# Audio tower, expert layers: gates repeated over partitions by DMA, first expert layer in float32

### Which function is being tuned?

```python
h = relu(x @ sW1 + sb1); h = relu(h @ sW2 + sb2); shared = h @ sW3 + sb3
h = relu(einsum('baf,efh->ebah', x, eW1) + eb1)        # 4 experts, 64 -> 128
h = relu(einsum('ebah,ehg->ebag', h, eW2) + eb2)       # 128 -> 64
o = einsum('ebag,ego->ebao', h, eW3) + eb3             # 64 -> 64
# gates: softmax of x @ gW + gb, the two largest kept and normalised again
out = shared + sum over experts of gate * o
```

### What does the change do?

The spreading products and the bank G go. ScalarE copies the turned gates once more in full float32 into `full`, and the sync engine's queue issues eight DMAs for each unit, each of which writes one row of `full` into 64 partitions of a tile in SBUF, also called G. VectorE's step zg reads the second layer's product straight from PSUM and does the relu and the gate in one instruction: the larger of product and minus bias, times gate. What that leaves out, gate times bias through the third layer, is added to the bias matrix `third`, which is worked out once. The bias product's high and low parts become one product, with the gates' parts repeated in the rows of gT. The first expert layer becomes a float32 product of 64 rows for each of the two token groups; steps `ww0` to `ww3` issue two of these one behind the other, one in each half of the rows. PLAN has a new order and the step that empties three of the banks is on VectorE. The weights are prepared earlier, in slots of the stage before.

```diff
 PLAN = [
+    ("empty_s0", 0), ("empty_w0", 0), ("z0", 0), ("empty_s1", 0), ("root1", 3), ("centre2", 1), ("z1", 0),
+    ("z3", 0), ("gT", 0), ("square2", 1), ("empty_w4", 0), ("var2", 1), ("empty_w7", 0), ("empty_w2", 0),
+    ("scale2", 1), ("turn2", 1), ("zg0", 0), ("square1", 3), ("z2", 0), ("y1", 0), ("empty_w5", 0), ("empty_w6", 0),
+    ("logits", 1), ("y2", 0), ("zg1", 0), ("xs", 1), ("zg2", 0), ("turn1", 2), ("exp1", 1), ("y_rows", 0),
+    ("zg3", 0), ("ct", 2), ("split_gates", 2), ("scale1", 2), ("lg", 1), ("t", 1), ("empty_t", 1), ("exp2", 1),
+    ("var1", 3), ("gates1", 1), ("y_turn", 0), ("empty_w1", 1), ("out", 2), ("gates2", 1), ("root2", 3), ("ww1", 1),
+    ("s", 1), ("ww0", 1), ("turn_gates", 1), ("y", 0), ("gates3", 1), ("ww2", 1), ("new", 2), ("ww3", 1),
+    ("empty_w3", 1), ("y0", 1),
 ]
...
             elif name[0] == "w":
-                wait(pe, split_done, u + 1)
-                b, c = bank_of(name), (2 * (n // 4) + n % 2) * 128
-                x = xsplit[k][n // 2 % 2][:, :].bitcast(F32R)
-                mm(A[b][:, 0:QF], w1_high[:, c:c + 128].bitcast(F32R), x, start=True, stop=False)
-                mm(A[b][:, 0:QF], w1_low[:, c:c + 128].bitcast(F32R), x, start=False, stop=True)\
-                    .then_inc(a_filled[b], 1)
+                wait(pe, xs_done, u + 1)
+                for p, job in enumerate(RING_JOBS[name]):
+                    r, b = 64 * p, bank_of(job)
+                    mm(A[b][:, 0:QF], w("eW1", 64, a=n * 128, b=n * 128 + 128, first=r), xs[k][r:r + 64, :],
+                       start=True, stop=True).then_inc(a_filled[b], 1)
...
-            elif name[0] == "g" and name[1:].isdigit():
-                n = int(name[1:])
-                wait(pe, gt_done, u + 1)
-                wait(pe, zg_done, 4 * u + n)
-                c = n * 128
-                mm(G[:, 0:QF], spread[:, c:c + 128].bitcast(F32R), gT[k][:, :].bitcast(F32R),
-                   start=True, stop=True).then_inc(g_psum, 1)
...
                 if part == 2:
-                    for half in (third_high, third_low):
-                        last = mm(Y[:, 0:QF], half[:, :].bitcast(F32R), gT[k][:, :].bitcast(F32R), start=False,
-                                  stop=half is third_low)
+                    pe.wait_ge(gt_zero, 2)
+                    last = mm(Y[:, 0:QF], third[:, :].bitcast(F32R), gT[k][:, :].bitcast(F32R), start=False, stop=True)
...
             elif name == "gT":
                 wait(act, gt_psum, u + 1)
                 wait(act, y_psum, u - 1)
-                nc.scalar.activation(gT[k][0:4 * E, :].bitcast(F32R), B[0:4 * E, 0:QF], ACT.Copy)\
-                    .then_inc(gt_done, 1)
-            elif name[0] == "r" and name[1:].isdigit():
...
-                nc.scalar.activation(zr[n % 2][:, :], A[b][:, 0:QF], ACT.Relu,
-                                     bias=w("b_e2", a=n // 2, b=n // 2 + 1)).then_inc(a_emptied[b], 1)
+                wait(act, g_spread[k], DMAS * (u // 2))
+                nc.scalar.activation(full[k][64:96, :], B[64:96, 0:QF], ACT.Copy).then_inc(g_wanted, 1)
+                nc.scalar.activation(gT[k][0:64, :].bitcast(F32R), B[0:64, 0:QF], ACT.Copy).then_inc(gt_done, 1)
...
             elif name[:2] == "zg":
                 n = int(name[2:])
-                wait_emptied(dve, f"z{n}", u)
-                wait(dve, g_psum, 4 * u + n + 1)
+                b = bank_of(f"z{n}")
+                wait_filled(dve, f"z{n}", u)
+                wait(dve, g_spread[k], DMAS * (u // 2 + 1))
                 wait(dve, (pair0_psum, y_psum)[n // 2], u)
-                v.tensor_tensor(zg[n][:, :], zr[n % 2][:, :], G[:, 0:QF], ALU.mult).then_inc(zg_done, 1)
+                v.scalar_tensor_tensor(out=zg[n][:, :], in0=A[b][:, 0:QF], scalar=below[:, n // 2:n // 2 + 1],
+                                       in1=G[k][n][:, :], op0=ALU.max, op1=ALU.mult).then_inc(a_emptied[b], 1)
...
+                def spread(u):
+
+                    k = u % 2
+                    sp.wait_ge(g_wanted, u + 1)
+                    for n in range(4):
+                        wait_emptied(sp, f"z{n}", u - 2)
+                    for n in range(4):
+                        for e in two:
+                            r = 64 + n % 2 * E + n // 2 * 2 + e
+                            row = full[k][r:r + 1, :].rearrange("p (o f) -> p o f", o=1).broadcast_to([1, 64, QF])
+                            sp.dma_start(G[k][n][64 * e:64 * e + 64, :], row).then_inc(g_spread[k], 16)
+
+                spread(0)
                 for u in range(NQ):
+                    if u + 1 < NQ:
+                        spread(u + 1)
                     sp.wait_ge(y_done, u + 1)
```

More of the change, by code:

```diff
@@ L69 @@
     ("r_mc", D), ("r_ve", D), ("r_hopw", H), ("r_out", D), ("r_gb", E),
-    ("r_delta", WN), ("r_lower", E * E), ("r_higher", E * E), ("spread", 4 * 128), ("third_b", 128),
+    ("r_delta", WN), ("r_lower", E * E), ("r_higher", E * E), ("third_m", 256), ("third_b", 128),
 ])
@@ L1246 @@
 PLAN = [
[9 rows of a table removed]
-]
-EMPTIES = {"empty_w0": "scalar", "empty_w1": "scalar", "empty_w2": "scalar", "empty_w3": "scalar", "empty_w4":
-    "scalar", "empty_w5": "scalar", "empty_w6": "vector", "empty_w7": "scalar", "empty_t": "scalar", "empty_s0":
-    "scalar", "empty_s1": "scalar"}
[8 rows of a table added]
+]
+EMPTIES = {"empty_s0": "scalar", "empty_w0": "scalar", "empty_s1": "vector", "empty_w4": "vector",
+    "empty_w7": "vector", "empty_w2": "scalar", "empty_w5": "scalar", "empty_w6": "scalar", "empty_t": "scalar",
+    "empty_w1": "scalar", "empty_w3": "scalar"}
 RING = 5
[L1261 to L1264, removed]
+RING_JOBS = {"t": ("t",), "s": ("s0", "s1"), **{f"ww{q}": (f"w{q // 2 * 4 + q % 2}", f"w{q // 2 * 4 + q % 2 + 2}") for q in range(4)},
+             **{f"z{j}": (f"z{j}",) for j in range(4)}}
+EARLY = [[("square1", 0), ("weights", 0)],
+         [("square1", 1), ("var1", 0), ("root1", 0), ("third", 0)],
+         [("scale1", 0), ("var1", 1), ("root1", 1), ("third_split", 0)],
          [("turn1", 0), ("ct", 0), ("scale1", 1)],
@@ L1269 @@
          [("scale2", 0), ("turn2", 0)]]
+PREPARE = ("weights", "third", "third_split")
 def project_and_experts(nc, sb, bank, sem, w, s, hid, comb, out, used, comb_ready, retrieval):
@@ L1276, in project_and_experts @@
         two = range(2)
+        DMAS, SET_UP = 8 * 16, 7
         room = [[x, 0, 6 * width] for x, width in zip(used, (2 * QF, QF, QF))]
@@ L1290, in project_and_experts @@
         ex, top = take("ex", [HP, QT * E], st), take("top", [HP, QT], st)
+        third, third_sum = sb("third", [128, 2 * D], st), take("third_sum", [128, 2 * D], st)
+        of_b2, below = take("of_b2", [128, 256], st), take("below", [128, 2], st)
+        gsplit = take("gsplit", [HP, QT // 2 * 96], st)
+        parts = gsplit[:, :].rearrange("p (t q c g) -> p t q c g", q=3, c=4, g=2 * E)
+        gate_twice = parts[:, :, 2:3, 0, :].broadcast_to([HP, QT // 2, 2, 2 * E])
         B = bank("B", st)
@@ L1302, in project_and_experts @@
         ahead = [(name, u) for section in sections[:-first] for name, u in section if 0 <= u < NQ]
-        early = [[step for step in slot if step in ahead] for slot in EARLY]
+        early = [[step for step in slot if step in ahead or step[0] in PREPARE] for slot in EARLY]
         begun = {step for slot in early for step in slot}
@@ L1323, in project_and_experts @@
         (ct_psum, ct_done, out_psum, new_done, xs_psum, xs_done, lg_psum, lg_done, g_step, g_exp, gates_done,
-         gt_psum, gt_done, split_done, g_psum, zg_done, shared_psum, pair0_psum, y_psum, yt_done, yr_psum, y_done,
+         gt_psum, gt_done, g_wanted, third_psum, shared_psum, pair0_psum, y_psum, yt_done, yr_psum, y_done,
          set_up) = (sem("tl_" + n) for n in (
              "ct_psum", "ct_done", "out_psum", "new_done", "xs_psum", "xs_done", "lg_psum", "lg_done", "g_step",
-             "g_exp", "gates_done", "gt_psum", "gt_done", "split_done", "g_psum", "zg_done", "shared_psum",
+             "g_exp", "gates_done", "gt_psum", "gt_done", "g_wanted", "third_psum", "shared_psum",
              "pair0_psum", "y_psum", "yt_done", "yr_psum", "y_done", "set_up"))
         out_stored = [sem(f"out_stored{k}") for k in two]
+        third_step, gt_zero = sem("third_step"), sem("gt_zero")
+        g_spread = [sem(f"g_spread{k}") for k in two]
         b_read = {"turn1": ct_done, "out": new_done, "turn2": xs_done, "logits": lg_done, "turn_gates": gt_done}
@@ L1348, in wait_b @@
             at = b_uses.index((name, u))
-            if at:
+            if at == 0:
+                pe.wait_ge(set_up, SET_UP)
+            else:
                 before, v = b_uses[at - 1]
@@ L1428, in gpsimd @@
                 wait(pool, gt_psum, u)
-                nc.gpsimd.tensor_tensor(parts[:, :, 1, :], features(gw[:, :], 2 * E), parts[:, :, 0, :], ALU.subtract)\
+                nc.gpsimd.tensor_tensor(parts[:, :, 0:2, 1, :], gate_twice, parts[:, :, 0:2, 0, :], ALU.subtract)\
```

(112 more changed lines are left out.)

### What did one profiled run look like?

The page is one execution under the profiler, slowest core; times in us unless marked ns, Lnnn a source line. Parts: engine busy times, 40 slices in busy tenths (PEclk is TensorE's granted clock), DMA queues, the critical chain, the costliest instruction groups (busy, mean ns, idle before and its releaser), DMA issues. The chain is left out here.

```text
span 469.3 us, 7385 instructions
## 1 busy us (share of the span) xinstructions
PE 401.4 (86%) x2254; PEld 286.9 (61%) x2254; DVE 319.3 (68%) x671; ACT 258.9 (55%) x438; POOL 123.4 (26%) x136
## 2 busy tenths in 40 slices
PE   3950079999999449999999999959999999999993
PEld 1640056777767338988998898956555456456441
DVE  0379859394858766667767869766768768778631
ACT  4787627566667365324333433136696686786761
POOL 0000072636262442332333227210220220220100
PEclk9985569999999659999999999987999999999998
DMA  1240000000000000000000000000010000000001
GB/s 37 73 177 1 1 1 0 0 0 0 0 1 1 1 1 0 2 1 0 0 0 0 0 0 1 0 2 0 0 24 19 5 23 13 11 22 13 10 22 23
DMA packets 8513, 5.72 MB, mean 12 GB/s; under 512 B 8080, under 2 KB 8208, under 8 KB 8360
## 3 DMA queue, kind: packets, MB, share of 16 engines
q1 hardware_dynamic: 8488, 5.41, 3.8%
HBM read 3.37 MB, written 2.04 MB: 12 GB/s over the span
## 5 line engine op out<-in xcount | busy, mean ns | idle before, releaser
L1003 ACT ACTIVATE sm<-at_f 125x250 f32<-125x250 f32 x32 | 12.1, 378 | 65.8 <-PE at_d L1078 65.7
L953 POOL TENSOR_TENSOR turned<-ua,vb 128x250 f32<-128x250 f32 x32 | 22.9, 716 | 84.2 <-DVE vb L1167 84.2
L1415 ACT ACTIVATE h<-A,main 128x500 f32<-128x500 f32 x56 | 34.9, 676 | 6.3 <-PE A L1455 6.3
L1384 POOL TENSOR_TENSOR cen<-cen,main 125x8 f32<-125x8 f32 x16 | 26.4, 1667 | 43.6 <-DVE cen L1369 43.6
L775 POOL TENSOR_TENSOR rstd<-var,main 125x8 f32<-125x8 f32 x8 | 13.0, 1642 | 85.0 <-DVE var L695 85.0
L1182 DVE TENSOR_TENSOR sm<-at_d,main 125x500 f32<-125x500 f32 x32 | 21.7, 677 | 16.1 <-PE at_d L1078 16.0
L527 PE MATMUL in<-main,xn 125*128 125x125 f32 x32 | 5.8, 311 | 30.4 <-DVE xn L704 30.4
L1166 DVE TENSOR_TENSOR ua<-cs,at_ab 128x500 f32<-128x500 f32 x32 | 21.5, 672 | 14.3 <-PE at_ab L1052 14.1
L1672 DVE TENSOR_TENSOR zg<-zr,G 128x500 f32<-128x500 f32 x32 | 21.5, 672 | 13.6 <-ACT zr L1568 11.5
L1463 PE MATMUL A<-h,main 128*64 128x500 f32 x128 | 30.0, 589 | 0.0
L1078 PE MATMUL at_d<-qq,kk 64*125 64x125 f32 x128 | 27.4, 294 | 0.0
(11 more groups left out here) (293 smaller groups left out, 1170.5 us busy)
## 6 DMA issues: line engine op xcount, KB each, us to landing
main<-main_pack SPq DMA_DIRECT2D x1, 2565.5 KB, 9.2
tower_out<-y SPq DMA_DIRECT2D x8, 125.0 KB
tower_out<-y SPq DMA_DIRECT2D x8, 124.0 KB
win<-windows SPq DMA_DIRECT2D x4, 148.4 KB
tok<-tok_pack SPq DMA_DIRECT2D x1, 129.0 KB, 2.1
```

The lines of the kernel that those rows point to most:

```text
L953: g(x[:, 0, :], y[:, 0, :], z[:, 0, :], ALU.subtract)
L1384: nc.gpsimd.tensor_tensor(N.rstd[u % 2][:, :], N.var[u % 2][:, :], w("minus_half", HP), ALU.pow)\
L1415: x = nc.scalar.activation(dst[:, :], src, ACT.Relu, bias=bias)
```

### What were the times without the change?

| | before |
|---|---|
| median of 3 runs | 476.25 us (473.05 to 476.53) |
| the profiled execution: its own time, its span | 471.35 us, 469.3 us |
| TensorE matmul busy, whole span | 401.4 us (86%) |
| VectorE / ScalarE / GpSimd busy, whole span | 319.3 / 258.9 / 123.4 us |
| window 370 to 390 us: TensorE busy | 19.82 of 20.00 us |
| the same window: VectorE / ScalarE busy | 15.89 / 13.55 us |
| the same window: granted TensorE clock | 1.00 |
| turns of the output, first and last of eight units | 340.6 and 462.9 us |

### What was expected?

TensorE bounded the last stage at 17.5 us a unit; its work would fall to 16.1 us, but a 9.3 us transfer would make the loop 21 us, eight units losing some 28 us: 505 us, range 462 to 620.

### Did it help?

| | before | after |
|---|---|---|
| median of 10 runs | 471.73 us (471.04 to 476.72) | 701.91 us (700.12 to 706.42) |
| span of the profiled execution | 469.3 us | 699.6 us |
| TensorE / VectorE / ScalarE busy | 401.4 / 319.3 / 258.9 us | 422.4 / 319.0 / 226.1 us |
| output of a unit added, first and last unit | 341.3 and 463.2 us | 365.2 and 693.5 us |
| one unit (their distance, divided by 7) | 17.4 us | 46.9 us |

The account below looks back on a forecast made before the run.

Parts of the forecast that it names:

- the new wait: Between gate copy and gating in the last stage: the first gating waits for all eight 128 KB pieces; slower by over 1%: 0.57.
- the big load: Rate reference for the transfer: a load of 2565 KB in 9.2 us, writing 128 partitions, behind a first piece of 2.1 us.
- half the rate: Gate transfer at half the big load's rate: 9.3 us, loop 21 us, eight units losing some 28 us, 505 us.
- far worse, over 600 us: Gate transfer case: a rate that follows the number of source partitions would put the kernel over 600 us.
- full rate: Gate transfer at the big load's rate: about 5.5 us, loop 17.5 us, no change.
- The rest of the loop: Gating of this unit, next unit's gates on VectorE and transposes: about 14 us before, an estimated 12 us after.
- The sum for TensorE: TensorE's work for one last-stage unit: net about 1.4 us less than 17.5 us, leaving 16.1 us.
- the float32 pairs: First expert layer on TensorE: four pairs at 1.04 us, 4.2 us, replace sixteen split products of 3.7 us; no gain.
- the gate products: Four TensorE products per unit that go, at most 0.49 us each.
- one bias product: One TensorE product per unit that goes, about 0.2 us.
- The sentence on the other side: Strongest opposing case: pieces land within 4 us, TensorE stays the limit at 16.1 us a unit, kernel takes 465 us.

### Why was the prediction wrong?

**The main cause.** The gates of a unit are fetched by eight DMAs that read eight neighbouring partitions, 64 times each, and such neighbours together give only about 33 GB/s: the transfer takes 31.4 us. It lies in a loop (copy of the gates, transfer, VectorE's product with the gates, called gating, then the gates of the next unit) that can hide about 4 us of it. With the transfers left out and all else kept, the changed kernel took 455.77 us in place of 701.91; with each DMA reading 64 partitions once, same bytes and same packets, it took 506.58 us.

**The term that was mis-sized.** The prediction had the direction right, with a chance of 0.57 for slower. It saw the new wait, saw that it lies in the loop of a unit, and saw that one partition is read where the big load uses all; then it took "half the rate" of that load for the transfer, an estimate with no row behind it: 9.3 us, a unit of 21 us, 505 us. The transfer measured 31.4 us, about a ninth of the load's rate (33 GB/s against 286, from 2565.5 KB of 1024 B in 9.2 us), and a unit took 46.9 us. Eight of 128 partitions were read, and a rate that goes with their number, a sixteenth of 286, would have been 18 GB/s; the prediction named that as "far worse, over 600 us", without a price or a chance of its own, and put its upper bound at 620. What was measured lies between the two. Without a row for reading a few partitions, the two bounds, full rate and rate by partition, were the forecast, and the middle was a guess.

What the limit follows is shown by the pair of runs in which each DMA read four partitions 16 times: adjacent ones gave 29 GB/s and 745.89 us, ones 8 apart about 90 GB/s and 554.86 us. The Trainium skill, page "SBUF — State Buffer", section "Door 1: The DMA port swizzle", says which partitions share: 64 to 67 lie on one port and 68 to 71 on another; and in its table of transfers of 1 MiB it gives 27.6 GB/s for partitions 0 to 3 and 196 for 0 to 63. The traces agree, with 29 GB/s where a DMA read four adjacent partitions and 160 to 193 where it read 64, and also with the changed kernel, whose slow stretches show 26.7 GB/s. Its faster stretches would fit pieces from both groups of four in flight together; the records do not name the piece that a packet belongs to, so that is not shown.

**The rest of the loop.** The prediction put the stretch from the first gating of a unit to the end of the next copy of gates at about 12 us, without a row for it. With the transfers left out it was 12.0 us (first gating at 393.77, copy done at 405.77). In the changed kernel it was 16.3 us (496.7 to 513.0), where TensorE was granted 0.67 of its clock after its pause: a product of the third layer took 1041 ns in place of 582 (medians). So a unit of that part is 31.4 us of transfer and 16.3 us of the rest, 47.7 us. Against the 16.0 us without transfers it loses some 27 us to transfer that nothing hides, and some 4 us to the slow clock. The prediction put the clock at nothing. That the clock alone makes the difference of 4.3 us is read from the two traces; no run held the clock fixed.

Neither of the faster sources tried saves the change: reading four partitions 8 apart took 554.86 us, against 472.92 before. Where each DMA read 64 partitions once, the first gating stood about 7 us (once 8.1) behind the first issue, but the stretch from there to the next first issue took 14.1 to 17.0 us (0.6 us of it a second copy that those DMAs wait for), a unit 22.4 us, and the kernel 34 us more than the one before. That its 506.58 us lie next to the forecast 505 is chance: the transfer was shorter than the 9.3 us forecast, and the longer stretch, with TensorE's clock at 0.74 to 0.92 in the five windows of 20 us from 340 to 440 us, made up for it.

**The sum for TensorE.** The prediction had 16.1 us a unit without a wait: the float32 pairs no cheaper than the split products, the gate products and one bias product saved. Its terms (1.96 us for the gate products and 0.2 for the bias product, less 0.5 for the pairs) come to a saving of 1.7 us at most; it took 1.4. With the transfers left out a unit took 16.0 us, and the pairs 3.9 us against 3.7 for the products that they replace. The sentence on the other side, 465 us, was for pieces that land within 4 us; with no transfer at all it was 455.77 us, 9 us less than that. Some 6 us of these lie ahead of the units: the first unit's output was added at 335.6 us, in the kernel before at 341.3. Most of the others lie in the time that the prediction started from, 476.25 us from three runs, where the kernel before took 472.92 beside this run.

### What carries over to other kernels?

Repeating one row over many partitions by DMA inside SBUF was held here to what its source could give (33 GB/s), far below what the same DMAs moved from 64 partitions (160 to 193 GB/s): count the source partitions, and ask whether they are neighbours, before using the rate of a large load. A transfer that is asked for in the same unit that uses it enters the loop at its full length; work out first how much of it the loop can hide (here about 4 us: a unit of 16.0 us less a stretch of 12.0). Where a product on a busy TensorE is replaced by a wait, the clock that falls meanwhile is a second price: some 4 us a unit behind the long wait here, and a pause of 4.0 us was already followed by products at nearly twice their time (1.94 us in place of 1.01).

### What did the hardware show that was not expected?

- A DMA that reads four adjacent partitions 16 times each and one that reads four 8 apart differ threefold (about 35.3 and 11.5 us for a unit's 1.02 MB), with the same shapes.
- The shape with four source partitions occupied about 4 of the 16 DMA engines (share 0.24 and 0.28), the shapes with one row read 64 times, or 64 rows, most of them (0.77 to 0.87). The Trainium skill, page "DMA: Bandwidth & Descriptors", section "Why a DMA increments its semaphore by 16 and not by 1", lets the outermost sizes of the two sides choose the number of engines; that agrees with about 4 here.
- A source limit shows as busy DMA engines: a packet of 2000 B took 1.04 us where it took 0.15 us from 64 partitions, so a DMA share of 0.87 stood beside 33 GB/s, and one of 0.85 beside 185 GB/s. Share and rate have to be read together.
